# Second layer of a mixture-of-experts kernel: one 512-column read of high and low weights, one PSUM bank per row half

## The chip, the cores and the metric

The kernel runs on one core of one Trainium2 chip. The metric is the device time of one execution in microseconds, smaller being better. Three runs of the kernel before gave 636.8, 639.13 and 639.91 us, with a median of 639.13.

## What is computed

The input x has 16 sequences of 256 tokens with 256 features. The part that matters here is the last one, a mixture of 8 experts of which each token uses two:

```python
h_flat = h.reshape(-1, D)                                   # 4096 tokens x 256, rotated and normalised
probs = jax.nn.softmax(h_flat @ router_w, axis=-1)
gates, idx = jax.lax.top_k(probs, TOPK)                     # TOPK = 2
...
hid = jax.nn.relu(jnp.einsum('nd,edf->nef', h_flat, exp_w1) + exp_b1)   # 256 -> 1024
eout = jnp.einsum('nef,efd->ned', hid, exp_w2) + exp_b2                 # 1024 -> 256
y = jnp.einsum('ned,ne->nd', eout, combine)
return x + y.reshape(x.shape)
```

## The kernel before

The first 130 us or so rotate and normalise the tokens, choose two experts for each, and scatter the token rows to a buffer in HBM, sorted by expert. They are untouched by the change. Then a loop goes over tiles of 256 sorted rows (ET), each with one expert. With the inputs shown here there are 37 tiles that hold rows.

Precision: every float32 operand of the two layers is split into a high part (a cast to float32r) and a low part (what is left of it). A product is then three matmuls: high times high, high times low weights, low times high weights. `wts` holds two experts (slots 0 and 1); of each slot, first WE = 4096 columns of high parts, then WE columns of low parts. Within such a side, the second layer's weights begin at DC * FF = 2048, with D = 256 columns for each of the FC = 8 chunks of the hidden features.

The tile loop is software-pipelined. In step s an engine works, in this order, on:

- TensorE (`pe`): four transposes of tile s (L1116), the first layer of tile s-1 (48 matmuls, L1133, written once for each slot), the second layer of tile s-2 (48 matmuls, L1165). In the second layer the weights are the moving operand with 256 columns, and the hidden activations are the stationary one; so both matmuls of `hid_hi` for one chunk load the same 128x128 block again.
- ScalarE (`act`): `hin_hi` of tile s (L644), the eight ReLU evictions of tile s-1 (L654), then the two gate multiplications of tile s-2 (L666). After a tile that ends an expert it casts the next expert's weights (L677).
- VectorE (`dve`): `hin_lo` of tile s (L951), three small copies for tile s-1 (L961 to L963), the split of the hidden activations into `hid_hi` and `hid_lo` in two halves (L969, L971), then bias and eviction of the second layer of tile s-2 (L980).
- GpSimd (`pool`): two scatter-adds of tile s-2 to the output (L504), and at the end of an expert the low parts of the next expert's weights (L518).
- The sync engine loads the rows of tiles ahead of time (L356).

Semaphores set the order between the engines. `hid_low` tells TensorE that a tile's hidden activations are split; `l2_done` tells VectorE that the second layer of a tile is complete; `y_biased` tells ScalarE that VectorE has evicted it, and tells TensorE that the PSUM bank is free again.

The eight PSUM banks: 0 and 1 for the transposes, 2 to 5 for the first layer, 6 and 7 for the second layer. Tile t uses bank 6 + t % 2, both row halves (r = 0, 1) side by side in it. So TensorE waits at L1158 for the eviction of the tile two before.

The loop is written as 7 peeled steps, a loop over 24 steps unrolled by 4 in which every tile is sure to hold rows, and a loop over 8 steps unrolled by 4 in which each step has an If and an Else body (L278: with and without a new tile), since the number of tiles depends on the data. Two more steps end it.

Of the kernel before, what the change touches and what calls it, by code (L numbers as in the profile page):

```python
# [5 lines left out]
ALU = mybir.AluOpType  # L6
# [8 lines left out]
P = 128  # L15
B, S, D = 16, 256, 256
N = B * S
E, FF, TOPK = 8, 1024, 2
SUBJ, SE, SH = 32, 64, 128
DC = D // P  # L20
FC = FF // P
# [6 lines left out]
ETB = ET // P  # L28
# [9 lines left out]
WE = DC * FF + FC * D  # L38
# [12 lines left out]
def moe_kernel(nc, x, theta, phi, itok, ln_g, ln_b, subj_emb, hyp_w1, hyp_b1, hyp_w2, hyp_b2,  # L51
# [10 lines left out]
    with ExitStack() as ctx:  # L62
# [3 lines left out]
        def sem(name):  # L66
            return ctx.enter_context(nc.semaphore(name))
# [100 lines left out]
        b2_all = sb("b2_all", [P, E * D])  # L168
        stage = sb("stage", [P, WE])
        wts = sb("wts", [P, 2 * 2 * WE], F32R)  # L170
# [7 lines left out]
        y_raw = sb("y_raw", [P, 2, ETB, D])  # L178
# [10 lines left out]
        hid_hi = sb("hid_hi", [P, 2, FC * ET], F32R)  # L189
        hid_lo = sb("hid_lo", [P, 2, FC * ET], F32R)  # L190


        ps = ctx.enter_context(nc.psum_tensor("ps", [P, 8, NB], F32))
# [5 lines left out]
        b1_ps = ps[:, 5, NB // 2:NB // 2 + E * FC]  # L199
        hin_ps = [ps[:, 0, :], ps[:, 1, :]]  # L200
        hid_ps = ps[:, 2:2 + HB, :]
        y_ps = [ps[:, 6, :], ps[:, 7, :]]

        angles_in = sem("angles_in")
        style_in = sem("style_in")
# [47 lines left out]
        hid_low = sem("hid_low")  # L253
        l2_done = sem("l2_done")
        meta = sem("meta")
        y_biased = sem("y_biased")
        y_ready = sem("y_ready")
        added = sem("added")
# [59 lines left out]
        def later(s, tile):  # L318

            return not isinstance(s, int) or s >= tile  # L320
# [215 lines left out]
        def _(act):  # L536
# [101 lines left out]
            def step(s, u, sure):  # L638
                if exists(s, 0) and sure:
                    i = u % 2  # L640
                    act.wait_ge(hin_t, s + 1)
                    if later(s, 2):
                        act.wait_ge(l1_done, (s - 1) * HB)
                    nc.scalar.copy(hin_hi[:, i, :], hin_ps[i]).then_inc(hin_high, 1)  # L644
                if exists(s, 1):
                    with if_real(act, s - 1, sure):
                        t, i = s - 1, (u - 1) % 2
                        act.wait_ge(meta, t + 1)
                        for k in range(FC):
                            if later(s, 2) and k % (FC // 2) == 0:  # L650
                                act.wait_ge(hid_low, (t - 1) * 2 + (k // (FC // 2) + 1))
                            if k % 2 == 0:
                                act.wait_ge(l1_done, t * HB + (k // 2 + 1))
                            last = nc.scalar.activation(hid[:, k * ET:(k + 1) * ET],  # L654
                                                        hid_ps[:, k // 2, (k % 2) * ET:(k % 2 + 1) * ET], ACT.Relu,
                                                        bias=b1[:, i, k:k + 1])
                            if k % 2 == 1:
                                last.then_inc(hid_read, 1)
                if exists(s, 2):
                    with if_real(act, s - 2, sure):  # L660
                        t, i = s - 2, (u - 2) % UNROLL
                        act.wait_ge(y_biased, t + 1)
                        if later(s, 4):
                            act.wait_ge(added, (t - 1) * (16 * ETB))
                        for r in range(ETB):
                            last = nc.scalar.mul(y[:, i % 2, r, :], y_raw[:, i % 2, r, :], gate[:, i, r:r + 1])  # L666
                        last.then_inc(y_ready, 1)


                        if isinstance(t, int) and t == 0:  # L670
                            act.wait_ge(table_ready, 1)
                        split = act.value_load(table[0:1, T_SPLIT, bass.ds(t, 1)], min_val=0, max_val=1)
                        with act.If(split > 0):
                            e = act.value_load(table[0:1, T_EXPERT, bass.ds(t, 1)], min_val=0, max_val=E - 1)
                            slot = act.value_load(table[0:1, T_SLOT, bass.ds(t, 1)], min_val=0, max_val=1)
                            act.wait_ge(stage_in, (e + 3) * 32)
                            nc.scalar.copy(wts[:, bass.ds(slot * (2 * WE), WE)], stage[:]).then_inc(w_high, 1)  # L677

            tile_loop(act, step)

        @block.vector
        def _(dve):
# [264 lines left out]
            def step(s, u, sure):  # L947
                if exists(s, 0) and sure:
                    i = u % 2
                    dve.wait_ge(hin_high, s + 1)  # L950
                    nc.vector.tensor_tensor(hin_lo[:, i, :], hin_ps[i], hin_hi[:, i, :], ALU.subtract).then_inc(hin_low, 1)  # L951
                if exists(s, 1):
                    with if_real(dve, s - 1, sure):
                        t, i, k = s - 1, (u - 1) % 2, (u - 1) % UNROLL
                        e = dve.value_load(table[0:1, T_EXPERT, bass.ds(t, 1)], min_val=0, max_val=E - 1)
                        dve.wait_ge(hin_t, t + 1)
                        if later(s, 1 + UNROLL):

                            dve.wait_ge(added, (t - (UNROLL - 1)) * (16 * ETB))

                        nc.vector.tensor_copy(b1[:, i, :], b1_all[:, bass.ds(e * FC, FC)])  # L961
                        nc.vector.tensor_copy(gate[:, k, :], got[:, k, :, bass.ds(e + D, 1)])
                        nc.vector.tensor_copy(dest[:, k, :], got[:, k, :, D + E]).then_inc(meta, 1)  # L963
                        if later(s, 3):
                            dve.wait_ge(l2_done, t - 1)
                        for h in range(2):
                            cols = slice(h * half, (h + 1) * half)
                            dve.wait_ge(hid_read, t * HB + (h + 1) * (HB // 2))
                            nc.vector.tensor_copy(hid_hi[:, i, cols], hid[:, cols]).then_inc(hid_high, 1)  # L969
                            dve.wait_ge(hid_high, t * 2 + (h + 1))  # L970
                            nc.vector.tensor_tensor(hid_lo[:, i, cols], hid[:, cols], hid_hi[:, i, cols],  # L971
                                                    ALU.subtract).then_inc(hid_low, 1)
                if exists(s, 2):
                    with if_real(dve, s - 2, sure):
                        t, i = s - 2, (u - 2) % 2
                        e = dve.value_load(table[0:1, T_EXPERT, bass.ds(t, 1)], min_val=0, max_val=E - 1)
                        dve.wait_ge(l2_done, t + 1)
                        if later(s, 4):
                            dve.wait_ge(y_ready, t - 1)
                        nc.vector.tensor_tensor(y_raw[:, i], y_ps[i].rearrange("p (r d) -> p r d", d=D),  # L980
                                                b2_all[:, None, bass.ds(e * D, D)].to_broadcast([P, ETB, D]),
                                                ALU.add).then_inc(y_biased, 1)


            step(0, 0, True)
# [36 lines left out]
        def _(pe):  # L1022
# [84 lines left out]
            def step(s, u, sure):  # L1107
                if exists(s, 0) and sure:
                    i, k = u % 2, u % UNROLL
# [10 lines left out]
                if exists(s, 1):  # L1120
                    t, i = s - 1, (u - 1) % 2
# [30 lines left out]
                if exists(s, 2):  # L1152
                    with if_real(pe, s - 2, sure):
                        t, i = s - 2, (u - 2) % 2
                        slot = pe.value_load(table[0:1, T_SLOT, bass.ds(t, 1)], min_val=0, max_val=1)
                        pe.wait_ge(hid_low, (t + 1) * 2)
                        if later(s, 4):
                            pe.wait_ge(y_biased, t - 1)  # L1158
                        for r in range(ETB):
                            for k in range(FC):  # L1160
                                tokens = slice(k * ET + r * P, k * ET + (r + 1) * P)
                                for part, against in ((hid_hi, (0, 1)), (hid_lo, (0,))):
                                    for w in against:
                                        off = slot * (2 * WE) + (w * WE + DC * FF + k * D)
                                        last = nc.tensor.matmul(y_ps[i][:, r * D:(r + 1) * D], part[:, i, tokens],  # L1165
                                                                wts[:, bass.ds(off, D)],
                                                                start=(k == 0 and part is hid_hi and w == 0),
                                                                stop=(k == FC - 1 and part is hid_lo))
                        last.then_inc(l2_done, 1)

            tile_loop(pe, step)

# [25 lines left out]
```

## Time and profile before

| | us |
|---|---|
| runs shown | 636.8, 639.13, 639.91 (median 639.13) |
| profiled execution, its time | 636.31 |
| profiled execution, span first to last instruction | 634.7 |
| TensorE busy (matmul) | 516.6 |
| VectorE busy | 326.3 |
| ScalarE busy | 255.4 |
| GpSimd busy | 323.2 |
| mean granted TensorE clock | 0.897 of 2.4 GHz |

The span is divided among three stages: up to about 138 us routing; 138 to 623 us the tile loop, whose steps last near 12 us each; then the last tile's eviction and scatter. The durations of matmuls and weight loads in the profile overlap each other, since they are pipelined; the time that one takes from its neighbours is the distance between starts. The chain of waits shows a run of matmuls as one piece with a count, so that the piece divided by the count is this distance. "issue" is time in which an engine was idle though no wait of the profile explains it. PEq and PEldq are rows of TensorE's sequencer, which runs ahead of the array.

### The profile page before, as it was taken

Reading aid. Unit: us, or ns where it says so; the run is one execution under the profiler, and the core shown is the slowest. Engines: PE = TensorE matmul, PEld = TensorE weight load, DVE = VectorE, ACT = ScalarE, POOL = GpSimd, SP = SyncE. Lnnn points to the kernel's source line nnn. Section 1 sums busy time; section 2 is a strip of 40 time slices with the busy share of each in tenths; the row PEclk is TensorE's granted clock in tenths of the full one; section 3 lists DMA queues with packets and bytes.
Section 4 is the critical chain, followed back from the end, with each engine's and each line's share of the span. In section 5 each row is a group of like instructions: output and inputs, shape, how many; then the busy total and the mean of one; then the engine's idle time right before and its main releaser. Section 6 shows DMA issues by size and latency. Waiting matters only on the chain.

```text
span 634.7 us, 13289 instructions
## 1 busy us (share of the span) xinstructions
PE 516.6 (81%) x4010; PEld 508.1 (80%) x4011; DVE 326.3 (51%) x806; ACT 255.4 (40%) x549; POOL 323.2 (51%) x307
## 2 busy tenths in 40 slices
PE   0454553748999999999999999999999988879562
PEld 0354553737999999999999999999999988878562
DVE  2899686646545364375535534653564373423110
ACT  5555551334234534435354435434344433323210
POOL 4353665779723584494367429543954481111111
PEclk9995555558999999999999999999999997979787
DMA  7664633274724235235325421633173222111111
GB/s 198 254 206 126 204 106 107 103 214 141 208 46 69 36 105 116 34 99 126 58 34 151 82 34 34 183 50 44 24 194 58 33 54 38 22 20 20 20 20 20
DMA packets 41760, 58.54 MB, mean 92 GB/s; under 512 B 5504, under 2 KB 35328, under 8 KB 41568
## 3 DMA queue, kind: packets, MB, share of 16 engines
q0 software_dynamic: 18208, 35.27, 24.2%
q1 hardware_dynamic: 23168, 22.38, 12.6%
q8 instruction: 40, 0.66, 0.4%
q14 instruction: 24, 0.20, 0.1%
q10 hardware_dynamic: 320, 0.04, 0.0%
HBM read 32.40 MB, written 25.28 MB: 91 GB/s over the span
## 4 chain that ended last, share of the span: by engine, by line
PE 72%; DVE 8%; issue 7%; DMA 5%; POOL 5%; ACT 2%; SPq 0%; POOLq 0%; ACTq 0%; DVEq 0%
PE ps L1133 35%; PE ps L1165 34%; POOL sent_rows L480 4%; PE ps L1116 3%; DMA stage<-in_L_cond_exp_w_dram 2%; DVE z L804 1%; DMA xin<-in_x_dram 1%; DMA sent_rows<-rows,slot_u 1%; DVE st_t L768 1%; DMA got<-sent_rows 1%; DVE st L760 1%; ACT wts L607 1%; DVE xr L754 0%; ACT rows L584 0%; PE ps L1053 0%
## 5 line engine op out<-in xcount | busy, mean ns | idle before, releaser
L504 POOL DMA_INDIRECT out_dram<-y,dest x74 | 127.7, 1726 | 232.0 <-ACT y L666 171.1
L1133 PE MATMUL ps<-hin_hi,wts 128*128 128x256 f32 x1184 | 228.5, 291 | 16.1 <-issue 13.2
L1165 PE MATMUL ps<-wts,hid_hi 128*128 x1184 | 217.1, 285 | 5.7 <-issue 5.7
L1133 PEld LDWEIGHTS ps<-hin_hi,wts 128*128 128x128 f32 x1184 | 192.2, 197 | 18.9 <-issue 17.3
L1165 PEld LDWEIGHTS ps<-wts,hid_hi 128*128 128x128 f32 x1184 | 184.3, 190 | 5.9 <-issue 5.9
L1133 PE MATMUL ps<-hin_lo,wts 128*128 128x256 f32 x592 | 170.5, 288 | 0.0
L1165 PE MATMUL ps<-wts,hid_lo 128*128 x592 | 168.0, 284 | 0.0
L654 ACT ACTIVATE hid<-ps,b 128x256 f32<-128x256 f32 x296 | 114.2, 485 | 95.3 <-DVE dest L963 60.0
L1133 PEld LDWEIGHTS ps<-hin_lo,wts 128*128 128x128 f32 x592 | 116.6, 197 | 0.0
L1165 PEld LDWEIGHTS ps<-wts,hid_lo 128*128 128x128 f32 x592 | 113.1, 191 | 0.0
L666 ACT ACTIVATE y<-y_raw,gate 128x256 f32<-128x256 f32 x74 | 33.6, 502 | 186.2 <-DVE y_raw L980 178.2
L969 DVE CAST hid_hi<-hid 128x1024 fp32r<-128x1024 f32 x74 | 57.6, 778 | 88.5 <-ACT hid L654 88.5
L971 DVE TENSOR_TENSOR hid_lo<-hid,hid_hi 128x1024 fp32r<-128x1024 f32 x74 | 96.5, 1304 | 2.5
L480 POOL DMA_INDIRECT sent_rows<-rows,slot_u x64 | 66.0, 1031 | 44.7 <-DVE slot_u L891 26.1
L518 POOL TENSOR_TENSOR wts<-stage,wts 128x256 f32 x96 | 84.2, 913 | 5.1 <-ACT wts L677 5.1
L951 DVE TENSOR_TENSOR hin_lo<-ps,hin_hi 128x512 fp32r<-128x512 f32 x37 | 25.6, 692 | 93.6 <-ACT hin_hi L644 93.6
L980 DVE TENSOR_TENSOR y_raw<-ps,b_all 128x512 f32<-128x512 f32 x37 | 25.4, 688 | 64.6 <-PE ps L1165 64.6
L1053 PE MATMUL ps<-ident,z 128*128 128x128 f32 x64 | 15.6, 426 | 31.0 <-DVE z L804 31.0
L1053 PEld LDWEIGHTS ps<-ident,z 128*128 128x128 f32 x64 | 12.7, 224 | 32.3 <-DVE z L804 32.3
L1116 PE MATMUL ps<-ident,got 128*128 128x128 f32 x148 | 23.6, 285 | 17.4 <-DMA got<-sent_rows 9.4
L458 POOL TENSOR_TENSOR wts<-stage,wts 128x256 fp32r<-128x256 f32 x32 | 26.2, 850 | 13.8 <-ACT wts L607 13.7
L1116 PEld LDWEIGHTS ps<-ident,got 128*128 128x128 f32 x148 | 17.7, 146 | 18.5 <-DMA got<-sent_rows 9.9
(166 smaller groups left out, 375.0 us busy)
## 6 DMA issues: line engine op xcount, KB each, us to landing
stage<-in_L_cond_exp_w_dram POOLq DMA_DIRECT2D x16, 1024.0 KB, 8.0
got<-sent_rows SPq DMA_DIRECT2D x37, 265.0 KB, 2.9
xin<-in_x_dram SPq DMA_DIRECT2D x8, 512.0 KB, 5.9
out_dram<-xr SPq DMA_DIRECT2D x8, 512.0 KB, 3.4
sent_rows<-pad_rows SPq DMA_DIRECT2D x9, 265.0 KB, 4.7
out_dram<-y,dest POOLq DMA_INDIRECT x74, 4.0
b_all<-in_L_cond_exp_b_dram SPq DMA_DIRECT2D x1, 1024.0 KB, 7.8
sent_rows<-rows,slot_u POOLq DMA_INDIRECT x64, 2.7
```

Source lines behind the costliest of these rows:

```text
L458: last = nc.gpsimd.tensor_tensor(wts[:, lo], stage[:, cols], wts[:, hi], ALU.subtract)
L480: nc.gpsimd.indirect_dma_start(out=sent, out_offset=bass.IndirectOffsetOnAxis(ap=slot_u[:, k, i:i + 1], axis=0), in_=rows[:, i, :], in_off ...
L504: nc.gpsimd.indirect_dma_start(out=out, out_offset=bass.IndirectOffsetOnAxis(ap=dest[:, i, r:r + 1], axis=0), in_=y[:, i % 2, r, :], in_of ...
L518: last = nc.gpsimd.tensor_tensor(wts[:, bass.ds(slot * (2 * WE) + (WE + q * PIECE), PIECE)], stage[:, q * PIECE:(q + 1) * PIECE], wts[:, b ...
L654: last = nc.scalar.activation(hid[:, k * ET:(k + 1) * ET], hid_ps[:, k // 2, (k % 2) * ET:(k % 2 + 1) * ET], ACT.Relu, bias=b1[:, i, k:k + 1])
L666: last = nc.scalar.mul(y[:, i % 2, r, :], y_raw[:, i % 2, r, :], gate[:, i, r:r + 1])
L969: nc.vector.tensor_copy(hid_hi[:, i, cols], hid[:, cols]).then_inc(hid_high, 1)
L971: nc.vector.tensor_tensor(hid_lo[:, i, cols], hid[:, cols], hid_hi[:, i, cols], ALU.subtract).then_inc(hid_low, 1)
L1053: last = nc.tensor.transpose(zt_ps[n % 2][:, i // 2, q:q + P], z[:, n % 2, i, c * P:(c + 1) * P], ident[:])
L1116: last = nc.tensor.transpose(hin_ps[i][:, c * ET + r * P:c * ET + (r + 1) * P], got[:, k, r, c * P:(c + 1) * P], ident[:])
L1133: last = nc.tensor.matmul(hid_ps[:, k // 2, (k % 2) * ET:(k % 2 + 1) * ET], wts[:, off:off + P], part[:, i, tokens], start=(c == 0 and w = ...
L1165: last = nc.tensor.matmul(y_ps[i][:, r * D:(r + 1) * D], part[:, i, tokens], wts[:, bass.ds(off, D)], start=(k == 0 and part is hid_hi and ...
```

## The change

The second layer's two PSUM banks are divided by row half r and no longer by tile parity. In each bank, columns 0 to 255 gather the products with the high weights, and columns 256 to 511 those with the low weights. One matmul of `hid_hi` reads both weight sides of a chunk as a moving operand of two runs of 256 columns, 4096 columns apart, and writes the whole bank; one matmul of `hid_lo` with the high weights adds to the first half. `l2_done` counts row halves. VectorE adds for each row half first the second half of the bank and the bias, then the first half of the bank, with a new semaphore `y_summed` between them. ScalarE's gate multiplication waits per row half. TensorE waits before each row half for the same half of the tile just before.

```diff
-        y_ps = [ps[:, 6, :], ps[:, 7, :]]
+        y_ps = [ps[:, 6 + r, :].rearrange("p (w d) -> p w d", d=D) for r in range(ETB)]
+        w_sides = wts[:].rearrange("p (s w e) -> p s w e", s=2, w=2)
...
+        y_summed = sem("y_summed")
...
                         t, i = s - 2, (u - 2) % UNROLL
-                        act.wait_ge(y_biased, t + 1)
                         if later(s, 4):
                             act.wait_ge(added, (t - 1) * (16 * ETB))
                         for r in range(ETB):
+                            act.wait_ge(y_biased, t * ETB + (r + 1))
                             last = nc.scalar.mul(y[:, i % 2, r, :], y_raw[:, i % 2, r, :], gate[:, i, r:r + 1])
...
                         if later(s, 3):
-                            dve.wait_ge(l2_done, t - 1)
+                            dve.wait_ge(l2_done, (t - 1) * ETB)
...
-                        dve.wait_ge(l2_done, t + 1)
                         if later(s, 4):
                             dve.wait_ge(y_ready, t - 1)
-                        nc.vector.tensor_tensor(y_raw[:, i], y_ps[i].rearrange("p (r d) -> p r d", d=D),
-                                                b2_all[:, None, bass.ds(e * D, D)].to_broadcast([P, ETB, D]),
-                                                ALU.add).then_inc(y_biased, 1)
+                        for r in range(ETB):
+                            dve.wait_ge(l2_done, t * ETB + (r + 1))
+                            nc.vector.tensor_tensor(y_raw[:, i, r, :], y_ps[r][:, 1, :],
+                                                    b2_all[:, bass.ds(e * D, D)], ALU.add).then_inc(y_summed, 1)
+                            dve.wait_ge(y_summed, t * ETB + (r + 1))
+                            nc.vector.tensor_tensor(y_raw[:, i, r, :], y_ps[r][:, 0, :], y_raw[:, i, r, :],
+                                                    ALU.add).then_inc(y_biased, 1)
...
-                        if later(s, 4):
-                            pe.wait_ge(y_biased, t - 1)
                         for r in range(ETB):
+                            if later(s, 3):
+                                pe.wait_ge(y_biased, (t - 1) * ETB + (r + 1))
                             for k in range(FC):
                                 tokens = slice(k * ET + r * P, k * ET + (r + 1) * P)
-                                for part, against in ((hid_hi, (0, 1)), (hid_lo, (0,))):
-                                    for w in against:
-                                        off = slot * (2 * WE) + (w * WE + DC * FF + k * D)
-                                        last = nc.tensor.matmul(y_ps[i][:, r * D:(r + 1) * D], part[:, i, tokens],
-                                                                wts[:, bass.ds(off, D)],
-                                                                start=(k == 0 and part is hid_hi and w == 0),
-                                                                stop=(k == FC - 1 and part is hid_lo))
-                        last.then_inc(l2_done, 1)
+                                cols = slice(DC * FF + k * D, DC * FF + (k + 1) * D)
+                                nc.tensor.matmul(y_ps[r], hid_hi[:, i, tokens], w_sides[:, bass.ds(slot, 1), :, cols],
+                                                 start=(k == 0), stop=(k == FC - 1), skip_group_check=True)
+                                last = nc.tensor.matmul(y_ps[r][:, 0, :], hid_lo[:, i, tokens],
+                                                        w_sides[:, bass.ds(slot, 1), 0, cols],
+                                                        start=False, stop=(k == FC - 1), skip_group_check=True)
+                            last.then_inc(l2_done, 1)
```

## Rows read from the trace of the kernel before

**Rows 1.** The page: busy time by engine, and the chain that ended last.

```profile
PE 516.6 (81%) x4010; PEld 508.1 (80%) x4011; DVE 326.3 (51%) x806; ACT 255.4 (40%) x549; POOL 323.2 (51%) x307
...
PE 72%; DVE 8%; issue 7%; DMA 5%; POOL 5%; ACT 2%; SPq 0%; POOLq 0%; ACTq 0%; DVEq 0%
```

**Rows 2.** Busy time by stretch of the tile loop: engines, PEclk, DMA share, GB/s.

```profile
149.70:509.30 359.60, 358.85 (x3000) 357.57 (x3000) 181.80 (x268) 155.71 (x333) 203.78 (x175) 1.00 0.38 83
509.30:623.20 113.90, 87.69 (x640) 85.62 (x640) 38.28 (x57) 28.96 (x67) 30.75 (x23) 0.88 0.18 24
```

**Rows 3.** Chain of waits in the sure steps: start, us, what.

```profile
252.82 5.76 PE ps L1165 x48
258.58 0.44 PE ps L1116 x4
259.02 5.73 PE ps L1133 x48
264.75 5.76 PE ps L1165 x48
270.51 0.44 PE ps L1116 x4
270.94 5.63 PE ps L1133 x48
276.58 5.76 PE ps L1165 x48
```

**Rows 4.** Chain of waits in the last steps.

```profile
515.90 5.75 PE ps L1165 x48
521.65 3.02 issue
...
553.99 3.58 issue
...
588.15 7.08 issue
...
609.93 4.79 issue
614.73 8.51 PE ps L1165 x48
```

**Rows 5.** Timeline of TensorE at the low clock, first and last of fourteen matmuls.

```profile
527.16 0.42 PE L1133 MATMUL ps<-hin_lo,wts 128*128 128x256 f32 x1
...
529.93 0.41 PE L1133 MATMUL ps<-hin_hi,wts 128*128 128x256 f32 x1
```

**Rows 6.** Groups by line and shape, TensorE: router product, eight moving columns.

```profile
L1067 PE MATMUL ps<-rw,h_t 128*128 128x8 f32 x128 | 26.1, 342 | 7.0 <-ACT h_t L575 7.0
```

**Rows 7.** Line L278 in 515 to 530 us: TensorE's sequencer at its branches.

```profile
L278 PEldq COMPARE_BRANCH  x2: 87/2446/4806, 519.4 to 524.3; - x2
```

**Rows 8.** Line L1165: register instructions of TensorE's sequencer, over the whole span.

```profile
L1165 PEldq FUSED_REGOPS  x592: 46/46/65, 155.8 to 616.7; - x198
```

**Rows 9.** Timeline of VectorE around an expert's end.

```profile
258.73 0.69 DVE L980 TENSOR_TENSOR y_raw<-ps,b_all 128x512 f32<-128x512 f32 x1 [1.95 <-PE ps L1165]
...
273.43 1.65 DVE L971 TENSOR_TENSOR hid_lo<-hid,hid_hi 128x1024 fp32r<-128x1024 f32 x1
275.00 0.68 DVE L980 TENSOR_TENSOR y_raw<-ps,b_all 128x512 f32<-128x512 f32 x1
...
285.88 0.68 DVE L980 TENSOR_TENSOR y_raw<-ps,b_all 128x512 f32<-128x512 f32 x1
```

**Rows 10.** Timeline of ScalarE in the same stretch.

```profile
259.54 0.91 ACT L666 ACTIVATE y<-y_raw,gate 128x256 f32<-128x256 f32 x2 [5.45 <-DVE y_raw L980]
261.96 3.63 ACT L677 CAST wts<-stage 128x4096 f32 x1 [1.51 <-issue]
```

**Rows 11.** Groups by line and shape, VectorE: statistics read from PSUM, 256 elements.

```profile
L768 DVE BATCH_NORM_STATS2 st_t<-ps 128x6 f32<-128x256 f32 x32 | 11.3, 414 | 2.1 <-PE ps L1053 2.1
```

## Prediction, made before the changed kernel was run

> **What bounds the kernel now.** I read the page first. TensorE is busy for four fifths of the span and makes 72% of the chain that ended last, while VectorE, ScalarE and GpSimd are each near half [rows 1]. Such shares average over stages, so the table by stretch comes next: in the sure steps TensorE is busy for 358.85 of 359.60 us at full clock, and VectorE for 181.80; in the last steps TensorE is busy for 87.69 of 113.90 us only, at a mean clock of 0.88 [rows 2]. So the sure steps are bound by TensorE alone, and the last ones by TensorE plus something else.
>
> The chain shows both. A sure step is three pieces without a gap: transposes 0.44 us, first layer 5.63 to 5.73, second layer 5.76, together 11.83 to 11.93 us [rows 3]. The second layer's 48 matmuls are thus 120 ns apart, the first layer's 117. In the last steps "issue" stands between the pieces: 3.02, 3.58, 7.08 and 4.79 us behind a second layer, and the last second layer takes 8.51 us in place of 5.76, part of it at the low clock [rows 4]. The 3.02 us are a branch: TensorE's sequencer stands at one for 4.81 us from 519.4 on, and the array, which still had 2.25 us of queued matmuls (521.65 less 519.4), runs dry [rows 4, 7].
>
> **What 120 ns are made of.** At the low clock (1.2 GHz) the same 256-column matmuls are 213 ns apart: thirteen distances in 2.77 us [rows 5]. That is 256 columns at one each clock, and nothing else. At 2.4 GHz the columns would take 106.7 ns, so 13.3 ns of the second layer's 120 are no columns. Two rows tell of the weight load. Four transposes with 128 moving columns take 0.44 us, 110 ns each [rows 3], where their columns need 53; and router products with 8 columns still take 26.1 / 128 = 204 ns at mostly the low clock [rows 6]. So a load of a 128x128 four-byte block takes nearly as long as 256 columns pass (about 107 to 110 ns at full clock). Load and columns go in parallel, but they are about equal, and I read the 13.3 ns as what it costs to have the two meet at every matmul.
>
> **Matmuls and loads.** Per chunk and row half three matmuls (3 x 120 = 360 ns) become two, one of 512 columns and one of 256. The columns are the same, 768; what goes is one matmul and one load of three. The 512 columns take 213.3 ns, which covers the next load by far. The following 256 columns stand beside the load for the next 512 ones, just as today, so I leave that one at 120. The pair: 213.3 + 120 = 333 ns, a saving of 27. Bounds: if every matmul carries 13.3 ns whatever its length, the pair is 226.6 + 120 = 346.6 (13.3 saved); if the 256-column one is bound by its load alone, as the transposes are, it is 213.3 + 110 = 323 (37 saved). I take 27, since the rows on loads make the equality of load and columns the cause. There are 16 pairs in a tile, so 0.43 us (0.21 to 0.59). At the low clock nothing is saved, as rows 5 leave no surplus. 36 tiles have their second layer at full clock, the last one about half of it [rows 4]: 36.5 x 0.43 = 15.8 us (7.8 to 21.6). All of it lies on TensorE's path.
>
> **Sequencer.** It runs one register instruction of 46 ns for each chunk and weight side, 592 / 37 = 16 in a tile [rows 8]. Afterwards it needs 8 to 32 in a tile, at most 1.5 us of 5.3, and 64 array instructions in place of 96; I cost it at nothing, hidden by the queue ahead of the array. The queue gives something back: 2.25 us at 120 ns are 19 matmuls waiting. If it holds 19 again, they last 19 x 167 ns = 3.2 us, and each of the four gaps behind a second layer shrinks by up to 0.9 us: 3.6 us. But the code is shorter, so all its blocks lie elsewhere, and a stall may appear or vanish. I take 2 us, with 3 lost as the other end; if the first gap then keeps the clock up, another 2.4 us could go.
>
> The Trainium skill, in "Runtime: NRT & Kernel Launch" (Instruction fetch mechanics), says that a taken branch whose target isn't in the window forces a fetch of the page. The 4.81 us at a branch agree; by that rule alone 11% less code would save fetches, and the sum would gain a microsecond or two that I don't count.
>
> **VectorE.** One add over 512 columns (0.69 us) becomes four over 256. No row has such an add; half of 0.69 is the lower bound, 0.34, and a read of 256 elements from PSUM takes 0.41 [rows 9, 11]. I take 0.41 as it has the fixed part: 1.66 us with 0.1 for the semaphore between two dependent adds, about 1.0 more in a step. VectorE goes from 51% to some 59% of a step, and nothing of it is on TensorE's path in most steps. The first half's adds can begin while TensorE works on the second. ScalarE's two multiplications together take 0.91 [rows 10]; the first now lies beside VectorE's last adds. Behind the very last matmul: 0.69 + 0.91 before, about 0.92 + 0.46 after, so 0.2 us less.
>
> **The new wait.** TensorE waited for the tile two before, now for the one just before. Its sequencer asks early, by some 2.25 us. Usually the eviction starts 0.2 us after the second layer and would be done 5 us before the next (258.73 against 264.75) [rows 3, 9]. It is close after the end of an expert: ScalarE casts weights for 3.63 us, the hidden split ends late, and the eviction behind it in VectorE's queue starts at 275.00, while the next second layer starts at 276.58 [rows 3, 9, 10]. The next one must wait for that split anyway. The first half's two adds end about 275.9, 0.7 us ahead of the first matmul that needs them; the second half has 2.8 us more. So it costs nothing, narrowly, at six expert ends. Queued behind this wait are only the matmuls of this tile and what follows.
>
> **Sum.** 15.8 + 2 + 0.2 = 18.0 us. The profiled execution took 636.31 us (span 634.7 and 1.6 around it), which makes 618.3. The median of the runs is 2.8 above it, so I forecast 621.
>
> **Rivals.**
> - *A fixed cost per matmul* (0.22). The 13.3 ns belong to each matmul, whatever stands beside it. Against it: they are absent at the low clock. For it: first and second layer differ by 3 ns, which loads don't explain. Gain 7.8 + 2.2 = 10: 629. "TensorE: Matmul & The Clock Gate" (Back-to-back issue gap) in the Trainium skill gives the fixed part as about 2.5 ns; by that figure this rival would save 1.5 us in the second layer. The trace's 13.3 ns speak against so small a surplus.
> - *VectorE and ScalarE become the bound after an expert's end* (0.07). Where nothing holds them but each other, a step of theirs lasts 285.88 - 275.00 = 10.88 us [rows 9]; with 1.0 more on VectorE and 0.45 less on ScalarE it is 11.4, just TensorE's new 11.4. If the adds are dearer, the lateness doesn't shrink but holds for some tiles. At most 1 us in two tiles at each of six ends, 12 us: 633.
> - *The wide operand streams slower* (0.05, slower). It has two runs, 16 KB apart, at an address in a register. If the second run came at half rate, the pair would be 106.7 + 213.3 + 120 = 440 ns, 80 more than now: 36.5 x 16 x 80 = 47 us, giving 683. It decides from 243 ns per wide matmul on, where the gain including the smaller gaps is gone. Nothing in the trace shows an operand of two runs, so nothing excludes it; the columns of one run come at full rate at both clocks.
> - *It doesn't do what it says* (0.04): the wide read is carried out as two matmuls with two loads. Then the sum is the present one: 639.
> - *More than forecast* (0.04): loads as the transposes', all gaps shorter, one spell at the low clock avoided: 21.6 + 3.6 + 2.4 + 0.2 = 27.8, so 611.
>
> **How the numbers follow.** The forecast itself has 0.58. The range 611 to 632 takes in the forecast with its bounds and the fixed-cost rival with a stall or so more; outside lie the slow operand, no change, most of the VectorE rival and a rest of the placement of code. Faster by over 0.5% (3.2 us, about what a measurement of this kernel can tell from no change): 0.58 + 0.22 + 0.07 + 0.04 = 0.91. Within 0.5%: 0.04. Slower: 0.05.
>
> **What would show it.** Second-layer pieces of the chain near 5.33 us with 32 matmuls, at 2.4 GHz; 5.55 would be the fixed cost, 5.76 or more the slow or split operand. At the low clock the 512-column matmuls should be 427 ns apart. First-layer pieces stay at 5.63 to 5.73. VectorE's adds at 0.41 us each. No wait of TensorE on VectorE's add of y_raw; if one shows in the tile after an expert's end, the second rival is on. The gaps behind a second layer should be 2 to 2.7 us in place of 3.02 and 3.58. The prediction is wrong if wide and narrow matmul don't come in 333 ns, or if code placement moves the last steps by over 5 us.

## The result and the profile after

The changed kernel took 609.42 us (608.89 to 610.25, 4 runs) against 637.96 us for the kernel before in the same comparison: a ratio of 0.9554, 95% interval 0.9524 to 0.9585. That is 28.5 us, 1.6 below the low end of the range. The profiled execution took 610.25 us, with a span of 608.6 in place of 634.7. Every time given for an experiment is the median of the runs in the chip's faster state; the one run in its slower state, 626.53 us with e4, is left out, though its trace is the only one of e4.

The page of the changed kernel, answering to [rows 1], and its fetches of instructions:

```profile
PE 507.1 (83%) x3418; PEld 472.9 (78%) x3419; DVE 355.5 (58%) x917; ACT 259.1 (43%) x549; POOL 318.1 (52%) x307
...
q8 instruction: 35, 0.57, 0.4%
...
PE 74%; DVE 8%; DMA 5%; POOL 5%; issue 5%; ACT 2%; SPq 1%; POOLq 0%; ACTq 0%
```

The kernel before has "issue" at 7%, and this for its fetches (packets, MB, share of the DMA engines):

```profile
q8 instruction: 40, 0.66, 0.4%
```

A block is 0.66 MB / 40 = 16 KB. Five fewer were fetched. By the DMA records, 25 blocks come from step 31 to the last matmul before, and 21 after; between 251 and 497 us neither kernel fetches one.

**Where the 26.1 us of span went.** The chain of waits gives the start of each step by its transposes. Before, of steps 3 and 31, with the end of the last second layer:

```profile
162.76 0.44 PE ps L1116 x4
...
496.82 0.43 PE ps L1116 x4
...
619.79 3.45 PE ps L1165 x26
```

After:

```profile
163.09 0.44 PE ps L1121 x4
...
491.40 0.44 PE ps L1121 x4
...
597.36 0.13 PE ps L1170
```

The 28 sure steps between took 334.06 us before and 328.31 after: 5.75 us gained, 0.21 in a step. By the starts of the matmuls 3.6 us of it are second layers (28 took 161.2 us before and 157.7 after, 0.13 us less in a tile). Another 1.7 us are short gaps behind transposes that the changed kernel has not, of which the chain shows these two, and the last 0.5 us lie in the first layers.

```profile
210.63 0.43 issue
...
306.49 0.22 issue
```

From step 31 to the last matmul it was 126.4 us before, and 106.1 after: 20.3 us gained in eight steps. Everything ahead of step 3 and behind the last matmul differs by less than 0.4 us. The same stretch, from step 31 to the last matmul, in the table by stretch (sum; busy time of PE, PEld, DVE, ACT, POOL; PEclk; DMA share; GB/s), first before, then after:

```profile
496.70:623.10 126.40, 100.17 (x746) 97.81 (x744) 42.05 (x63) 37.00 (x79) 39.31 (x32) 0.89 0.19 27
```

```profile
491.20:597.30 106.10, 95.62 (x618) 87.83 (x616) 48.44 (x87) 37.58 (x80) 38.86 (x32) 0.92 0.22 31
```

TensorE's idle time fell by 15.7 us, from 26.2 to 10.5, and its busy time by 4.6 us, with a mean clock of 0.92 in place of 0.89. Eight second layers account for 8 x 0.13 = 1.0 us of the busy time; I put the other 3.6 us down to less time at the low clock. The sequencer's stands at branches, counting those of over 0.7 us, add up to 24.9 us in this stretch before and to 15.7 after. So shorter stands account for 9.2 us of the idle time that went. The other 6.5 us I put down to stands that the array's queue covered better. The gaps in the chain, answering to [rows 4]:

```profile
539.46 2.55 issue
...
570.25 3.66 issue
...
589.00 1.10 issue
```

Four long gaps behind a second layer (18.5 us in sum) have become three shorter ones (7.3). The first gap of [rows 4], 3.02 us, has no successor at all.

**The pair of matmuls.** The timeline of TensorE in a sure step, changed kernel (start, duration, which overlaps the next):

```profile
299.96 0.39 PE L1168 MATMUL ps<-wts,hid_hi 128*128 x1
300.19 0.28 PE L1170 MATMUL ps<-wts,hid_lo 128*128 x1
300.31 0.39 PE L1168 MATMUL ps<-wts,hid_hi 128*128 x1
...
303.46 0.39 PE L1168 MATMUL ps<-wts,hid_hi 128*128 x1
303.69 0.28 PE L1170 MATMUL ps<-wts,hid_lo 128*128 x1
```

From 299.96 to 303.46 there are ten pairs, 350 ns each: about 232 from the wide to the narrow matmul, 118 from the narrow to the next wide one. Over whole second layers it is 5.63 us / 16 = 352. At the low clock, in the last second layer:

```profile
590.91 0.63 PE L1168 MATMUL ps<-wts,hid_hi 128*128 x1
591.34 0.41 PE L1170 MATMUL ps<-wts,hid_lo 128*128 x1
...
592.19 0.63 PE L1168 MATMUL ps<-wts,hid_hi 128*128 x1
592.62 0.41 PE L1170 MATMUL ps<-wts,hid_lo 128*128 x1
```

Here two pairs take 1.28 us, 640 ns each: 768 columns at 1.2 GHz and nothing more.

**VectorE.** Groups by line, changed kernel:

```profile
L983 DVE TENSOR_TENSOR y_raw<-ps,b_all 128x256 f32<-128x256 f32 x74 | 30.9, 417 | 22.0 <-PE ps L1170 21.7
L986 DVE TENSOR_TENSOR y_raw<-ps,y_raw 128x256 f32<-128x256 f32 x74 | 31.4, 424 | 2.5
```

No row of the waits has TensorE waiting for these adds.

### The profile page after: what moved, and what is told of

The parts are those of the page before. It is cut to its first block, busy times and chain, and to the rows that moved or that the text cites. A ratio compares the mean times of both kernels' runs of the same rounds, so it can differ in the third digit from the quotient of the medians.

```text
span 608.6 us, 12016 instructions
## 1 busy us (share of the span) xinstructions
PE 507.1 (83%) x3418; PEld 472.9 (78%) x3419; DVE 355.5 (58%) x917; ACT 259.1 (43%) x549; POOL 318.1 (52%) x307
## 4 chain that ended last, share of the span: by engine, by line
PE 74%; DVE 8%; DMA 5%; POOL 5%; issue 5%; ACT 2%; SPq 1%; POOLq 0%; ACTq 0%
PE ps L1138 36%; PE ps L1168 23%; PE ps L1170 12%; POOL sent_rows L482 4%; PE ps L1121 3%; DMA stage<-in_L_cond_exp_w_dram 2%; DVE z L806 1%; DMA xin<-in_x_dram 1%; DMA sent_rows<-rows,slot_u 1%; DVE st_t L770 1%; DMA got<-sent_rows 1%; DVE st L762 1%; ACT wts L609 1%; DVE xr L756 0%; ACT rows L586 0%
## 5 line engine op out<-in xcount | busy, mean ns | idle before, releaser
L506 POOL DMA_INDIRECT out_dram<-y,dest x74 | 122.4, 1654 | 209.1 <-ACT y L668 161.1
L1168 PE MATMUL ps<-wts,hid_hi 128*128 x592 | 211.4, 397 | 2.0 <-issue 2.0
L1170 PE MATMUL ps<-wts,hid_lo 128*128 x592 | 166.3, 281 | 0.0
L1168 PEld LDWEIGHTS ps<-wts,hid_hi 128*128 128x128 f32 x592 | 111.8, 189 | 28.0 <-issue 2.3
L1170 PEld LDWEIGHTS ps<-wts,hid_lo 128*128 128x128 f32 x592 | 111.8, 189 | 0.0
L668 ACT ACTIVATE y<-y_raw,gate 128x256 f32<-128x256 f32 x74 | 37.8, 510 | 159.0 <-DVE y_raw L986 152.8
L983 DVE TENSOR_TENSOR y_raw<-ps,b_all 128x256 f32<-128x256 f32 x74 | 30.9, 417 | 22.0 <-PE ps L1170 21.7
L1058 PE MATMUL ps<-ident,z 128*128 128x128 f32 x64 | 15.7, 426 | 31.2 <-DVE z L806 31.2
L1121 PE MATMUL ps<-ident,got 128*128 128x128 f32 x148 | 23.6, 284 | 13.6 <-DMA got<-sent_rows 9.2
L460 POOL TENSOR_TENSOR wts<-stage,wts 128x256 fp32r<-128x256 f32 x32 | 26.2, 851 | 14.0 <-ACT wts L609 14.0
L986 DVE TENSOR_TENSOR y_raw<-ps,y_raw 128x256 f32<-128x256 f32 x74 | 31.4, 424 | 2.5
```

The costliest lines, as they stand in the source:

```text
L506: nc.gpsimd.indirect_dma_start(out=out, out_offset=bass.IndirectOffsetOnAxis(ap=dest[:, i, r:r + 1], axis=0), in_=y[:, i % 2, r, :], in_of ...
L986: nc.vector.tensor_tensor(y_raw[:, i, r, :], y_ps[r][:, 0, :], y_raw[:, i, r, :], ALU.add).then_inc(y_biased, 1)
L1121: last = nc.tensor.transpose(hin_ps[i][:, c * ET + r * P:c * ET + (r + 1) * P], got[:, k, r, c * P:(c + 1) * P], ident[:])
L1168: nc.tensor.matmul(y_ps[r], hid_hi[:, i, tokens], w_sides[:, bass.ds(slot, 1), :, cols], start=(k == 0), stop=(k == FC - 1), skip_group_ch ...
L1170: last = nc.tensor.matmul(y_ps[r][:, 0, :], hid_lo[:, i, tokens], w_sides[:, bass.ds(slot, 1), 0, cols], start=False, stop=(k == FC - 1), ...
```

## The experiments

Two questions stood open. First: why is the wide matmul 232 ns and not 213? Second, and larger: what took 20 us off eight steps? For the second there were two theories. *Queue*: the array's queue holds longer matmuls and covers the sequencer's stalls. *Code*: the second layer is written with 32 matmuls in place of 48, so TensorE's code is shorter, and branches find their target more often.

**The place of the code, kernel before (e1, e12) and after (e4, e8).** 64 or 96 small matmuls at the start of TensorE's program, where it is idle, move all later code:

```diff
+            pe.wait_ge(consts, N_CONSTS)
+            for _ in range(64):
+                nc.tensor.matmul(ps[:, 0, 0:8], ones[:], ones[:, 0:8], start=True, stop=True)
             pe.wait_ge(small_in, 16 * N_SMALL)
             pe.wait_ge(style_in, 16 * N_STYLE)
-            pe.wait_ge(consts, N_CONSTS)
```

> The kernel before, with 64 small matmuls (128 instructions, half a 16 KB block) put at the start of TensorE's program, where it idles for 16 us. Nothing else moves but the place of all later code of TensorE. Theory 'placement' (most of the 20 us that went in the last steps hang on where the blocks of code lie when a branch is taken): the last steps change by more than 4 us either way, the time comes out between 620 and 645 us and not near 638. Theory 'queue' (the longer matmuls in the array's queue cover the stalls, the stalls themselves being what they were): within 2 us of 638.

> The kernel before with 96 small matmuls at the start. Placement alone: 632 to 642 us as with none (638) and with 64 (635). A value under 620 would say that the gain of the last steps was luck of the place and not the length of the code.

> The changed kernel with the same 64 small matmuls at the start of TensorE's program. Theory 'placement': the time moves from 609 us to anywhere between 600 and 630 us, by over 2 us. Theory 'queue': within 2 us of 609.

> The changed kernel with 96 small matmuls (192 instructions, three quarters of a block) at the start of TensorE's program. Theory 'placement': another value than 609 and 618 us, anywhere from 600 to 630. Theory 'queue': 609, which the run with 64 matmuls (618 us) already speaks against.

Measured: the kernel before 634.93 us with 64 (ratio to it without 0.9954, 0.9925 to 0.9982) and 637.73 with 96 (0.9994, 0.9974 to 1.0013). The changed kernel 617.55 with 64 (0.9664, 0.9641 to 0.9686) and 611.13 with 96 (0.9582, 0.9555 to 0.9608). So the place alone moves the changed kernel by 8 us with the same work, and the kernel before by 3. "Queue" had said within 2 us and fails at the first of these. "Placement" had said over 4 us in the last steps for e1, and they took 124.4 us in place of 126.4, so it misses there too; e12, e4 and e8 fell in its ranges. Where the 8 us of e4 lie no trace shows. But the two ranges, 635 to 638 and 609 to 618, don't meet: something other than luck of the place separates them. The gain of this change in this form of kernel lies between 17 and 29 us.

**Everything but the wide matmul (e2).**

```diff
-                                nc.tensor.matmul(y_ps[r], hid_hi[:, i, tokens], w_sides[:, bass.ds(slot, 1), :, cols],
-                                                 start=(k == 0), stop=(k == FC - 1), skip_group_check=True)
+                                nc.tensor.matmul(y_ps[r][:, 0, :], hid_hi[:, i, tokens], w_sides[:, bass.ds(slot, 1), 0, cols],
+                                                 start=(k == 0), stop=(k == FC - 1), skip_group_check=True)
+                                nc.tensor.matmul(y_ps[r][:, 1, :], hid_hi[:, i, tokens], w_sides[:, bass.ds(slot, 1), 1, cols],
+                                                 start=False, stop=(k == FC - 1), skip_group_check=True)
```

> The changed kernel, but each 512-column matmul is made as two of 256 columns, one for each weight side; banks by row half, the four adds of VectorE and the new waits stay. Both theories: the sure steps go back to 5.76 us for a second layer and 11.93 us a step, about 6 us. Theory 'queue': the last steps are as in the kernel before, 637 to 640 us in all. Theory 'placement': the code is about as long as before, so the last steps lose most of their gain too, but with some scatter: 625 to 642 us. If the banks or the adds had a price of their own on the path, more than 640.

Measured 639.35 us, ratio 1.0016 (1.0001 to 1.0032). The new banks, the four adds of VectorE and the new wait cost at most 2 us together, to within the 3 us that the place of the code can hide or add. All of the gain comes with the wide matmul, in one way or another. Between the two theories this run doesn't decide: the value lies in both ranges.

**Code length, first try (e3).** 20 dead matmuls behind each second layer under `pe.If(slot > 1)`.

> The changed kernel with 20 small matmuls (40 instructions) behind each second layer inside a branch that is never taken, so that the code is about as long as in the kernel before while the array works as in the changed one. Theory 'size or placement of code': the last steps lose a large part of their 20 us, the time is 616 to 632 us. Theory 'queue': only the extra branch of the sequencer, 0 to 3 us, so 609 to 613 us.

Measured 611.46 us (0.957, 0.9547 to 0.9592). Read by itself this would have buried the code theory. But the compiler knows the bounds of `slot`: by my count the built program has as many matmuls as the changed kernel and only nine branches more. This run is one more placement of the changed kernel, within the range of the others.

**Code length, in earnest (e9).**

```diff
                             last.then_inc(l2_done, 1)
+                        never = pe.value_load(table[0:1, T_SPLIT, bass.ds(t, 1)], min_val=0, max_val=2)
+                        with pe.If(never > 1):
+                            for _ in range(20):
+                                nc.tensor.matmul(ps[:, 0, 0:8], ones[:], ones[:, 0:8], start=True, stop=True)
```

> As the run with 20 dead matmuls, but now the condition comes from a table value of which the compiler doesn't know that it is never above 1, so that the 40 instructions really lie in the code behind each second layer (in the earlier one the compiler had left them out and only nine branches were more). Theory 'code size': the sequencer's stalls in the last steps come back to 25 us and more and so do the low-clock spells; 622 to 638 us. Theory 'matmuls': 610 to 614 us, the extra being only the load of a value and a branch in each step.

Measured 632.67 us (0.9926, 0.9903 to 0.9948): 23 of the 28.5 us are gone, though the array still does the changed kernel's matmuls. In the profiled execution (637.46 us, the longest of five) the stretch from step 31 to the last matmul is back at 126.0 us, and so is the count of fetched blocks, nearly:

```profile
498.60:624.60 126.00, 100.20 (x618) 91.36 (x615) 49.08 (x87) 37.80 (x79) 38.85 (x32) 0.88 0.19 26
...
q8 instruction: 39, 0.64, 0.4%
```

The load and the branch that each step has more cost little in the sure steps, which are slower than the changed kernel's by 2.1 us in all. In the last steps they don't: the sequencer stands at the new branch itself (times in ns, shortest, median and longest).

```profile
L1175 PEldq COMPARE_BRANCH  x37: 208/212/3805, 165.7 to 621.9; - x37
```

Three of its stands, 3.43 us at 520.1, 3.30 at 536.7 and 3.81 at 586.1, make 10.5 of the 28.0 us in the stretch, and neither kernel has this branch. So e9 shows that more code and one more branch in each step bring the stalls back under the same matmuls. It doesn't tell the length of the code from the number of its branches.

**The same code with other matmuls (e5, e6).** e5 keeps each instruction of the changed kernel, but from the second chunk on the wide matmul has 256 columns; the low-weight products of chunks 1 to 7 are left out. e6 takes the split kernel and gives its first matmul 512 columns, so the low products count twice.

```diff
-                                nc.tensor.matmul(y_ps[r], hid_hi[:, i, tokens], w_sides[:, bass.ds(slot, 1), :, cols],
+                                wide = (lambda v: v) if k == 0 else (lambda v: v[:, 0, :])
+                                nc.tensor.matmul(wide(y_ps[r]), hid_hi[:, i, tokens],
+                                                 w_sides[:, bass.ds(slot, 1), :, cols] if k == 0 else
+                                                 w_sides[:, bass.ds(slot, 1), 0, cols],
```

> The changed kernel's instructions one for one, but from the second chunk on the wide matmul reads and writes only its 256 high columns (the products with the low weights of chunks 1 to 7 are left out). The code lies exactly as in the changed kernel; the array works 2 x 7 x 115 ns less in each second layer, near 4.0 us in place of 5.6. Theory 'placement': the sequencer's stalls in the last steps are those of the changed kernel, 16 us in sum, and the gaps of the array grow only by what a shorter queue no longer covers, at most 1 us at each of three. Theory 'queue': without wide matmuls in the queue the stalls and gaps are those of the kernel before, 25 us and more, and the spells at the low clock are four again. If VectorE and ScalarE bound a step of 10.1 us, TensorE shows waits on them.

> The three matmuls per chunk of the split kernel, whose code is as long as that of the kernel before and lies as in it, but the first of them reads and writes 512 columns (the low products are counted twice). A pair becomes 350 + 117 ns, a second layer 7.5 us. Theory 'placement': stalls of the sequencer as in the split kernel, near 28 us, at the same steps. Theory 'queue': stalls and gaps as in the changed kernel, 16 and 11 us, two and a half spells at the low clock. In time: 37 x 1.7 = 64 us above the split kernel, or 20 us less than that.

Measured: e5 598.05 us (0.9373, 0.935 to 0.9395), e6 694.86 us (1.089, 1.0864 to 1.0916). The count of fetched blocks follows the code and not the matmuls: 35 in e5 as in the changed kernel, 40 in e6 as in the split one. The branches of over 0.7 us from step 31 to the last matmul add up to 17.5 us in e5 (15.7 in the changed kernel) and 25.2 in e6 (28.9 in the split one). That part is "code". In the other traces too, save that of e4, the shorter code (changed kernel, e3, e5, e7, e8) has 14.6 to 17.5 us of such stands in this stretch, the longer code (kernel before, e1, e2, e6, e9, e12) 23.6 to 28.9, whatever the matmuls. But the stretches show that the queue counts too; e5, then e6, then the split kernel:

```profile
478.80:585.10 106.30, 83.14 (x618) 80.59 (x616) 52.65 (x93) 40.08 (x87) 39.78 (x33) 0.92 0.24 36
```

```profile
548.70:681.20 132.50, 110.69 (x746) 102.81 (x744) 49.04 (x87) 37.51 (x79) 38.88 (x32) 0.92 0.18 25
```

```profile
499.30:627.20 127.90, 99.42 (x746) 97.11 (x744) 49.12 (x87) 37.77 (x79) 38.87 (x32) 0.89 0.18 26
```

e6 has more work per second layer, yet is idle for 21.8 us where the split kernel is for 28.5. Of these 6.7 us its shorter stands make 3.7, so that the longer queue covers 3.0. e5 is idle for 23.2 us where the changed kernel is for 10.5. Its stands are 1.8 us longer, and 7.0 us are another matter, since TensorE, with so little to do, waits for ScalarE's evictions and for VectorE. Over the whole span, then from step 31 on:

```profile
PE ps L1138 <- ACT hid L656: 24.8, 8, 5.0
...
PE ps L1138 <- ACT hid L656: 4.7, 1, 4.7
PE ps L1138 <- DVE hin_lo L953: 2.3, 1, 2.3
```

The changed kernel has no row of a matmul waiting for ScalarE's `hid`. That leaves 3.9 us for the shorter queue, where I had put 3 at most. So neither theory is right alone. In time e6 lies 55.5 us above the split kernel, between the 64 of "placement" and the 44 of "queue". TensorE can't be relieved by much more before ScalarE and VectorE bound the steps: e5's sure steps last 11.3 us for some 10.2 us of matmuls.

**One run of 512 columns (e7).** The wide matmul reads `w_sides[:, bass.ds(slot, 1), 0, both]`, with `both` the 512 neighbouring columns of two chunks, so other weights are multiplied than the reference's.

> The changed kernel, but the 512 columns of the wide matmul are one run of neighbouring columns of the high weights and not two runs 16 KB apart (so the weights multiplied are other ones than the reference's). It is about the distance from a wide matmul to the next, 232 ns where 213.3 are columns. Theory 'two runs cost 5 ns': 227. Theory 'the surplus grows with the columns at full clock': 232 still. Theory 'none but the fixed 2 to 3 ns': 216.

Timeline of e7:

```profile
300.87 0.39 PE L1169 MATMUL ps<-wts,hid_hi 128*128 x1
301.10 0.28 PE L1171 MATMUL ps<-wts,hid_lo 128*128 x1
301.22 0.39 PE L1169 MATMUL ps<-wts,hid_hi 128*128 x1
301.45 0.28 PE L1171 MATMUL ps<-wts,hid_lo 128*128 x1
```

0.23 and 0.12 us as before: two runs, 16 KB apart, cost nothing. The time was 612.32 us in a single run.

**Without the stalls (e10, e11).** If stalls at branches made the difference, both kernels should do well without them. TensorE's last eight loop steps get one body each, with an If around the transposes and one around each layer, in place of an If body and an Else body that both hold the two layers. The transposes move unchanged to a function `turn_rows`:

```diff
-                if exists(s, 0) and sure:
-                    i, k = u % 2, u % UNROLL
...
+                if exists(s, 0):
+                    with if_real(pe, s, sure):
+                        turn_rows(s, u)
...
-            tile_loop(pe, step)
+            tile_loop(pe, step, lambda pe, step, s, u: step(s, u, False))
```

> The changed kernel, but the last eight loop steps of TensorE have one body each with the three parts (transposes, first layer, second layer) behind an If of their own, in place of an If body and an Else body that both hold the two layers. Theory 'code size and jumps': the branch over an Else body is gone and the four steps fit TensorE's instruction memory better; gaps in the last steps fall from 11 us to under 6 us; 598 to 605 us. Theory 'matmuls': the gaps stay, 607 to 612 us.

> The kernel before with the same single bodies. Theory 'code size and jumps': it gains what the change gained in the last steps and more, 606 to 614 us, and the distance to the changed kernel with single bodies is what the matmuls alone are worth, 5.8 us in the sure steps and about 2 us in the others: 6 to 9 us. Theory 'matmuls cover the stalls': it stays above 625 us, and the distance is near 20 us or more.

Measured: changed kernel with it 593.66 us (0.9315, 0.9291 to 0.9339), kernel before with it 603.73 us (0.9471, 0.9449 to 0.9492). Both are below the ranges of both theories, but "code size and jumps" had the direction. The stretch from step 31 to the last matmul, changed kernel, then kernel before:

```profile
491.80:579.00 87.20, 87.20 (x618) 81.27 (x616) 48.19 (x87) 37.11 (x80) 39.23 (x32) 1.00 0.25 34
...
q8 instruction: 19, 0.31, 0.2%
```

```profile
497.60:588.60 91.00, 89.86 (x746) 88.57 (x744) 41.77 (x63) 35.95 (x79) 38.90 (x32) 1.00 0.23 32
...
q8 instruction: 21, 0.34, 0.2%
```

Idle time of 0.0 and 1.1 us, no spell at the low clock, half the fetches. The kernel before gains 34 us by code alone. And the two differ by 10.1 us: that is what the change is worth without the long stalls. 5.4 us of it are in the sure steps (333.8 against 328.4) and 3.8 in the last ones. There eight second layers account for 8 x 0.13 = 1.0 us. I read the rest as cover by the longer queue, since the kernel before still shows short gaps ahead of its first layers, and the changed one has none:

```profile
521.92 0.44 PE ps L1115 x4
522.35 0.39 issue
522.74 5.95 PE ps L1137 x48
...
546.56 0.44 PE ps L1115 x4
547.00 0.42 issue
547.42 5.95 PE ps L1137 x48
```

e10 is the fastest version found, 0.9315 of the kernel before and some 16 us faster than the changed kernel.

## Why the prediction missed

**Direction and place were right, the size was not.** 621 was forecast, 609.42 measured, under the range.

- *What bounds the kernel.* Right: TensorE alone in the sure steps, TensorE and its sequencer's stalls in the last ones.
- *Matmuls and loads: too high.* The term 333 ns for a pair measured 350. I took the wide matmul at 213.3; it is 232. The saving is 10 ns a pair in place of 27, and over a whole tile 0.13 us in place of 0.43: 36.5 x 0.13 = 4.7 us for 15.8, below even my lower bound of 7.8. The reasoning that load and columns must meet at every matmul falls, because a load of some 110 ns has ample cover in a matmul of 232, and the surplus is there all the same and larger. It is 11 to 13 ns at 256 columns and 19 at 512. The fixed-cost rival (226.6) fails by 5 ns too, though on the pair it came nearest (346.6), and e7 shows that the two runs are not those 5 ns. Low clock: right, 427 and 213 ns.
- *Sequencer: here the prediction failed.* I took "2 us, with 3 lost as the other end" for the queue and for "the code is shorter, so all its blocks lie elsewhere, and a stall may appear or vanish". I thought of a shorter code as a reshuffle with mean zero. The stretch gave 20.3 us. About 18 us of the whole gain are there only because branches stall: 28.5 less the 10.1 that the change is worth where none does (e10, e11). By my estimate the 20.3 us split into 9.2 of shorter stands, 6.5 of stands better covered by the queue, some 3.6 less at the low clock and 1.0 of matmuls. e9, with more code and more branches, loses 23 us under the same matmuls. The rule that the prediction quotes from the Trainium skill, "Runtime: NRT & Kernel Launch" (Instruction fetch mechanics), that a taken branch whose target isn't in the window forces a fetch, pointed at the right thing; the trace agrees, since each stand of 2.9 to 4.9 us has the fetch of a block in it. I priced it at a microsecond or two and left it out of the sum, though [rows 4] held 18 us of gaps behind second layers alone, besides the low clock behind them.
- *The queue's cover* was the right mechanism, but larger in sum than my 3.6 us at most: 6.5, part of it at small gaps that I hadn't counted. The changed kernel's branch of 4.88 us begins at 536.6 and the array runs dry at 539.46, a lead of 2.85 us. I expected 3.2 for the 2.25 of another branch; this one, at the loop's end, had 1.5 before (begun at 552.5, dry at 553.99, 4.56 us long):

```profile
L296 PEldq COMPARE_BRANCH  x2: 83/2481/4879, 536.6 to 594.3; - x2
```

- *VectorE* was right: 417 and 424 ns for 0.41 us, and its busy time went from 51% to 58% of the span. *The new wait* never showed, and e2 bounds banks, adds and wait together at 2 us, to within the 3 us of the code's place.
- *Rivals.* The slow operand, the operand split in two and the bound on VectorE are excluded by the rows above. "More than forecast" was nearest in time (611), but by another sum: 4.7 us of matmuls in place of 21.6. That the measured time is so near it is luck. Had only the matmuls' term been wrong, as it was, the forecast would have been some 11 us too fast; the sequencer's term, 2 us where the last steps alone gave 19.3, more than made up for it.

**What is open.** Which branches stall for a given length and place: moving the code by 96 small matmuls gave 611 us and by 64 gave 618, and I have no rule that says so beforehand. The one trace of e4, its run of 626.53 us, has 24.1 us of stands in the stretch in spite of its short code. Whether the length of the bodies or the number of branches counts for more was not separated, since e9, e10 and e11 change both. Also open is what slows the columns at the full clock; no run changed the type of the operands or the writing to PSUM.

## What to carry to other kernels

In a loop with data-dependent branches, TensorE's code length is a resource of its own: before costing the arithmetic of a change, count the instructions that it takes out of or puts into each body, and the "issue" gaps at branches that they may touch. Where an If and an Else body hold the same long work, one body with small conditions around its parts can be worth more than the change at hand, here 34 us against 10. To compare two versions fairly, measure each with its code moved by some dozens of small matmuls as well, or both without the stalls; and look in the built program whether dead code is still there.

## What the runs showed of the hardware that I had not expected

- Float32r matmuls at the full clock need more than the columns' time: 117 to 120 ns at 256 columns (106.7), 232 at 512 (213.3), whether the 512 are one run or two. At the low clock both are exact, 213 and 427 ns.
- The long stands of TensorE's sequencer at a branch took 2.9 to 4.9 us in the kernels before and after, and within each of them the fetch of a 16 KB block begins. The gaps that they leave in the array were mostly followed by a spell at 1.2 GHz, so that a stall costs again in the work behind it: before, 6.8 us each behind gaps of 3.02, 3.58, 7.08 and 4.79 us; after, 6.8, 6.8 and 3.4 us behind 2.55, 3.66 and 1.10. Without gaps, in e10, and with none above 0.5 us, in e11, the clock stayed at 1.00 to the last matmul.
- The same instructions in another place of the code: 609.4, 611.1 and 617.6 us.
